# Attention of an audio tower: all four pieces of a quad's values matmuls issued in every fourth slot

## What was changed

The four pieces of a quad are no longer called one per slot. In slots 1, 5, 9 and 13 all four pieces are called one after the other, behind every other TensorE call of that slot; the slot's second plain score, if it has one, now stands ahead of them. Quad 0 falls in slot 5, quad 1 in slot 9, quad 2 in slot 13, quad 3 in slot 1 of the next step. No instruction is added or removed, and the programs of the other engines are untouched.

```diff
                         if s == SLOT["output"] and tail:
                             project_out(b.next(-1))
-                        if s >= 4:
-                            values(b, s // 4 - 1, s % 4)
-                        elif tail:
-                            values(b.next(-1), 3, s)
                         if nxt:
                             for head in coming(s)[1:]:
                                 scores(b.next(1), head)
+                        if s % 4 == 1:
+                            for piece in range(4):
+                                if s >= 4:
+                                    values(b, s // 4 - 1, piece)
+                                elif tail:
+                                    values(b.next(-1), 3, piece)
```

## The program it belongs to

```python
dots = jnp.einsum('bhid,bhjd->bhij', q, k)          # 16 heads a sequence
attn = jax.nn.softmax(dots, axis=-1)
attn = attn.reshape(b, H, 2, n, n)
attn = attn[:, :, 0] - lam * attn[:, :, 1]          # pairs of heads
out = jnp.einsum('bhij,bhjd->bhid', attn, v)        # v is 32 wide
...  # norm over the 32, gate, out @ Wout + bout
```

## The kernel as it stood

| | |
|---|---|
| time, median of 3 runs | 758.94 us (757.74 to 767.17) |
| profiled execution | 765.19 us, span 763.4 us |
| TensorE matmul busy, whole span | 580.6 us (76%) |
| ScalarE, VectorE busy, whole span | 461.7 us (60%), 453.7 us (59%) |
| 250 to 300 us, in the attention | TensorE 50.00 us, ScalarE 39.90, VectorE 33.68, granted clock 1.00 |
| one step of the attention, slot 8's plain scores at 250.75 to those at 272.52 us | 21.77 us |

### One profiled run, no edit

One profiled execution on the slowest core, in us unless ns is written; L12 is line 12 of the kernel. 1 busy time (PEld: TensorE's weight loads), 2 busy tenths in 40 slices (PEclk: granted clock), 3 DMA queues, 4 the chain that ended last, 5 costly groups with the idle time before them and its releaser, 6 DMA issues. The chain is left out here.

```text
span 763.4 us, 15449 instructions
## 1 busy us (share of the span) xinstructions
PE 580.6 (76%) x5079; PEld 340.4 (45%) x5079; DVE 453.7 (59%) x853; ACT 461.7 (60%) x964; POOL 148.8 (19%) x138
## 2 busy tenths in 40 slices
PE   5304769999999999999999974688007671579996
PEld 2303334444545454445454434466004440557774
DVE  1987455677666666776666427645955464554444
ACT  2465657787787877877877765266323232636553
POOL 0803202232332212323320101100600000600000
PEclk9656889999999999999999985579557886679999
DMA  6000634334333344344333001000020112000000
GB/s 121 0 0 2 168 81 127 109 104 125 107 103 104 104 125 108 101 124 108 101 108 101 3 1 26 0 2 0 14 57 27 51 45 55 2 4 10 14 14 15
DMA packets 63123, 47.15 MB, mean 62 GB/s; under 512 B 28583, under 2 KB 56690, under 8 KB 62962
## 3 DMA queue, kind: packets, MB, share of 16 engines
q1 hardware_dynamic: 61834, 46.20, 23.6%
q10 hardware_dynamic: 1256, 0.53, 0.3%
HBM read 30.59 MB, written 15.72 MB: 61 GB/s over the span
## 5 line engine op out<-in xcount | busy, mean ns | idle before, releaser
L908 DVE TENSOR_REDUCE NM<-PS 128x2 f32<-128x510 f32 x256 | 168.3, 685 | 78.6 <-PE PS L693 78.3
L827 ACT ACTIVATE EX<-PS 128x512 f32<-128x512 f32 x256 | 147.1, 594 | 61.0 <-PE PS L702 59.3
L702 PE MATMUL PS<-QS,KS 99*128 99x256 bf16 x512 | 100.0, 277 | 3.9 <-DMA QS<-MT 3.6
L693 PE MATMUL PS<-KS,QS 96*128 96x255 bf16 x512 | 100.3, 279 | 3.0 <-DMA KS<-parts_scratch 2.4
L717 PE MATMUL PS<-EX,V 128*32 128x256 f32 (+1 forms) x1024 | 81.6, 391 | 0.1
L717 PE MATMUL PS<-EX,ones 128*32 128x256 f32 (+1 forms) x1024 | 81.6, 391 | 0.0
L702 PEld LDWEIGHTS PS<-QS,KS 99*128 99x128 bf16 x512 | 36.6, 98 | 74.1 <-issue 52.5
L693 PEld LDWEIGHTS PS<-KS,QS 96*128 96x128 bf16 x512 | 42.8, 99 | 48.7 <-issue 20.7
L985 POOL TENSOR_TENSOR O<-AH 128x256 f32<-128x256 f32 x32 | 23.3, 728 | 172.5 <-DVE AH L928 172.5
L563 POOL TENSOR_TENSOR QR<-QR,QP 128x512 f32<-128x512 f32 x28 | 31.9, 1159 | 107.9 <-ACT QR L787 107.9
L1512 PE MATMUL PS<-AW,FL 128*128 128x128 f32 x32 | 6.9, 351 | 51.2 <-DMA FL<-flat_scratch 51.2
(11 more groups left out here) (288 smaller groups left out, 1117.8 us busy)
## 6 DMA issues: line engine op xcount, KB each, us to landing
parts_scratch<-QP SPq DMA_DIRECT2D x32, 384.0 KB, 3.0
QS<-parts_scratch SPq DMA_DIRECT2D x32, 192.0 KB, 3.1
KS<-parts_scratch SPq DMA_DIRECT2D x32, 192.0 KB, 3.3
QS<-parts_scratch SPq DMA_DIRECT2D x32, 128.0 KB, 2.9
KS<-parts_scratch SPq DMA_DIRECT2D x32, 128.0 KB, 3.1
QS<-parts_scratch SPq DMA_DIRECT2D x32, 64.0 KB, 2.9
KS<-parts_scratch SPq DMA_DIRECT2D x32, 64.0 KB, 3.0
WF<-k SPq DMA_DIRECT2D x2, 657.0 KB, 6.8
```

The costliest lines, as they stand in the source:

```text
L693: mm = nc.tensor.matmul(PS[:, s % 2, NTP * j:NTP * j + NT], QS[t.p][0:STACK, s, TP * j:TP * j + TP], KS[t.p][0:STACK, s, 0:NT], start=True ...
L702: mm = nc.tensor.matmul(PS[:, 2 + s % 2, NTP * j:NTP * j + NTP], KS[t.p][:, ORDER[s], TP * j:TP * j + TP], QS[t.p][:, ORDER[s], :], start= ...
L827: nc.scalar.activation(EX[s // 4 % 2][:, s % 4].rearrange("p j t -> p (j t)"), PS[:, 2 + s % 2, :], ACT.Exp).then_inc(exps_ready, 1)
L908: nc.vector.tensor_reduce(NM[:, s, :], PS[:, s % 2, :].rearrange("p (j k) -> p j k", j=2)[:, :, 0:NT], AX.X, ALU.max, negate=True).then_in ...
```

## Measured

The kernel now needs 2.5% more time.

The changed kernel took 781.98 us (median of 5 runs, 781.24 to 785.46), the kernel before 763.48 us in runs beside it: a ratio of 1.0251, 95% interval 1.021 to 1.0292. It is slower by 2.5%. The kernel before was timed here more often than for the table ahead of the prediction, and its median lies 4.5 us higher than there.

What follows compares the result with a forecast made beforehand. The prediction took TensorE to bound the kernel before, at 21.77 us a step; blocks starving its readers would lengthen the step to 23.2 us, sixteen steps at 1.4 us more being 23 us: 782 us, range 762 to 800 us.

Steps and rivals of the forecast that it cites:

- TensorE limits the kernel before: Where the change acts, TensorE's instructions just about fill the step's 21.77 us; ScalarE and VectorE mostly wait for it.
- A piece among others saves 0.23 us: On TensorE, three of four pieces save 0.23 us each, 2.8 us per step; its own work falls to about 19.0 us.
- The block of 2.0 us: Four pieces in a row, 4 x 0.435 + 0.23 us, in which TensorE feeds nobody; VectorE idles some 1.5 us.
- two banks hold 1.28 us of its work: Each reader has two banks of scores ahead, lasting 1.28 us on VectorE and 1.07 us on ScalarE.
- the first new score comes 0.4 us behind the block: After each block of four pieces, the readers' first new score comes out about 0.4 us later.
- It does so at slots 1, 5 and 9: VectorE stands idle for some 1.5 us at each of these three slots.
- Slots 0 to 9 take 16.7 us instead of 14.3: VectorE's 11.6 us of maxima and scalings, with idles, the start and the last block, take 16.7 us, not about 14.3.
- slots 10 to 15 take 7.0 us instead of 7.45: The step's remaining slots, with the wait of scores 13 for ScalarE, take 7.0 us in place of 7.45.
- cut that to 23.2 us: The step of about 23.6 us was lowered to 23.2, allowing for exponentials that chain better than laid out.
- exponentials and the inverse root make scores 13 wait: In slots 10 to 15, scores 13 wait until ScalarE, idle through the block at slot 9, has worked through both.
- Sixteen steps at 1.4 us more are 23 us: Over the kernel's sixteen steps, each 1.4 us longer, the time rises by 23 us.

## Review

### Why the prediction was right

The prediction was 782 us, slower, and 781.98 us were measured. The main cause of the outcome: four pieces in a row keep TensorE from making scores for 1.87 us, VectorE, which takes the row maxima, runs out of work meanwhile, and TensorE then waits 2.52 us a step for maxima and 1.33 us for an exponential that stands behind ScalarE's inverse root, 3.85 us in all, against the 2.7 us that it saves on switches. That the maxima are the larger part is shown: when each maximum was taken over half of its row, the changed kernel fell from 782 to 761.0 us, while the same edit left the unchanged kernel's step at 21.77 us.

- *TensorE limits the kernel before, and the other engines have slack.* Right. With half maxima and half exponentials the unchanged kernel still needed 21.71 us a step and took 759.4 us.
- *A piece among others saves 0.23 us, three a quad, so TensorE's own work falls from 21.8 to about 19.0 us a step.* Right: 22.89 us less 3.85 us of waits is 19.04 us. The saving isn't an artefact of modelled ends: with both readers made lighter the kernel with blocks took 753.3 us and the one with single pieces 759.4 us. What is saved goes with the change between full-width and 32-column matmuls. The Trainium skill, TensorEngine Tiling (Array Packing), Key Properties, says that changing the tiling mode drains TensorE. The trace fits that with about 0.23 us for a change there and back, but no run here shows that the drain is what takes this time.
- *The block of 2.0 us starves VectorE for some 1.5 us, since two banks hold 1.28 us of its work and the first new score comes 0.4 us behind the block.* Right in kind, mis-sized in its terms, which by themselves add up to 1.1 us and not to 1.5 us. The idle measured 1.71 us: a block of 1.87 us, a first score for VectorE 0.65 us behind its end, and work for only 0.81 us ahead (five maxima from 250.80 for 3.06 us, the block from 253.05). The bank of a finished maximum holds no scores until TensorE has filled it again: the matmuls started 0.06 us behind the end of a maximum (250.55 to 250.61), and VectorE could read 0.42 us after such a start (255.15 to 255.57). That is 0.48 us, not much less than the 0.60 us between two maxima in a row. So of two banks one is mostly being filled, and little more than one maximum stands ahead. That is why pairs, blocks of 1.0 us, lost as well: 770.1 us. The same page of the Trainium skill, PSUM Bottleneck, says that tiling speeds up TensorE but not the evacuation of PSUM. Here the gathering sped TensorE up, the tiles being the same in both kernels, and the outcome is of that kind: the 2.7 us gained became waits for the two engines that read PSUM.
- *It does so at slots 1, 5 and 9.* Wrong in the count: the block at slot 9 stands behind the last plain score, and VectorE misses nothing there. Two idles of 1.7 us, 3.4 us in all, stand where the forecast had three of 1.5 us, 4.5 us. When the blocks stood in slots 2, 6, 10 and 14, in the hope of one starving block less, the kernel took 794.8 us.
- *Slots 0 to 9 take 16.7 us instead of 14.3, slots 10 to 15 take 7.0 us instead of 7.45.* Between the first turned scores of slots 10 and 0 lie 6.66 us (260.80 to 267.46), which leaves 16.2 us of 22.89 for slots 0 to 9; by the same reading they took 7.34 and 14.4 us before. Both were a little too long. The forecast added them up to 23.6 us and cut that to 23.2 us without a row for it; 22.89 us were measured.
- *In slots 10 to 15 exponentials and the inverse root make scores 13 wait.* Right, and it is the root: with halved exponentials the turned scores of slots 12 and 13 still started 1.33 us apart, against 1.55 us with whole ones, and the kernel took 779.2 us; with the root one slot earlier the step fell by 0.5 us.
- *Sixteen steps at 1.4 us more are 23 us.* The rise was 18.5 us, at 1.1 us a step. That the time still came out at 782 us is luck by 4.5 us: the kernel before was forecast from 758.9 us and measured 763.5 us beside the changed one, which made up for the rise that was too large.

Moving the second plain score ahead of the values, the other part of the change, cost little: alone it took 762.9 us, ratio 0.9999, with a step of 21.99 us in the trace, 0.22 us more than before.

### What to carry to other kernels

Short pieces of foreign work between the matmuls that feed other engines are not only a cost: they pace the feeding, and gathering them pays in full only while the readers' work ahead outlasts the block. Count that work ahead from the trace, and take off the time in which a freed bank is filled again (here 0.48 us, against 0.60 us for a maximum): two banks were worth 0.8 us of work and not 1.28. Gather such work where no reader waits for it: pairs in the six slots without plain scores gave nothing by themselves (764.2 us, ratio 1.0015), but moved ahead of the turn of the maxima, and with one inverse moved to an engine idle there, they gave 757.95 us against 763.21 us.

### What the runs showed of the hardware

With the blocks in slots 2, 6, 10 and 14 the granted clock fell in two of the steps in the middle of the attention, though the longest idle of TensorE ahead of the slow blocks in its steps of 24.8 us is 1.07 us by the trace. The timeline and the stretches around one of its two steps of 24.8 us:

```profile
242.03 0.39 PE L702 MATMUL PS<-QS,KS 99*128 99x256 bf16 x2 [1.06 <-ACT EX L829]
242.35 1.74 PE L717 MATMUL PS<-EX,V 128*32 128x256 f32 x16
243.84 1.95 PE L717 MATMUL PS<-EX,ones 128*32 128x256 f32 x16
245.73 0.52 PE L702 MATMUL PS<-QS,KS 99*128 99x256 bf16 x2
```

```profile
236.00:240.00 4.00, 3.79 (x45) 2.08 (x44) 3.17 (x9) 2.85 (x6) 0.00 (x0) 1.00 0.69 181
240.00:244.00 4.00, 2.79 (x28) 1.28 (x30) 1.23 (x2) 3.02 (x7) 0.73 (x1) 0.83 0.03 6
244.00:248.00 4.00, 4.00 (x40) 2.59 (x33) 0.53 (x2) 1.17 (x3) 0.00 (x0) 0.75 0.09 16
...
264.00:268.00 4.00, 2.79 (x34) 1.12 (x30) 1.96 (x3) 3.11 (x7) 0.73 (x1) 1.00 0.07 15
```

The block took 3.38 us (242.35 to 245.73) instead of 1.87 us. In the stretches from 240 and 244 us the granted clock was 0.83 and 0.75, so part of each ran at 1.2 GHz, the lower level. TensorE was busy for 2.79 us of the stretch from 240 to 244 us, in which the clock fell, but just as long of that from 264 to 268 us, a step later, in which it stayed at 1.00. The changed kernel, with 3.85 us of waits spread over a step, kept 1.00 in every stretch from 200 to 400 us. So the clock fell in a stretch whose longest idle was about 1 us, and in most steps with the same idles it didn't; what sets them apart stays open.

A reciprocal on VectorE took 1.75 us for 128x256 f32 from PSUM, where a product of the same shape took 0.41 us (line 928); ScalarE's two passes, logarithm and exponential, took 0.38 and 0.42 us. In the fastest version it stands where VectorE was idle for 2.21 us in the kernel before (ahead of line 934).

```profile
296.59 1.75 DVE L964 RECIPROCAL IN<-PS 128x256 f32<-128x256 f32 x1
```
